# Fourth layer's gate logits from extra columns of the value and projection products

## What was changed

The gate logits are no longer formed from the transposed normed tile. With S = 1/sqrt(var + eps) of the attention's own input norm, the residual sum is t + attention + bo, and t is a constant per row plus the normed input divided by S. So gate_w (its column means subtracted) is appended as 8 columns to the weights of v, and Wo times the same to the weights of the projection; VectorE joins the parts. At the end of the feed-forward setup, the new weights and the bias term are formed once. The four waits on the logits for bank 7 are gone or replaced by waits on the residual sum (t4). The transposition, its copy, the logits product and the clip are left out of this stage. The rotation moves ahead of the step's maxima.

```diff
+        w3 = sb("w3", [P, 2, GE])            # GE = 128 + 8
+        gate_bias = sb("gate_bias", [P, E3])
+        sd1 = sb("sd1", [P, NT])
+        ag3 = take([P, NT, E3])
# ScalarE
-                act.activation(vp3[...], ps[:, 7, 0:HW]..., ACT.Copy).then_inc(l3["vs"], 1)
+                v = ps[:, 7, 0:2 * GE].rearrange("p (t x) -> p t x", t=2)
+                act.activation(ag3[:, bass.ds(2 * b, 2), :], v[:, :, C:GE], ACT.Copy)
+                for t in range(2):
+                    ins = act.activation(vp3[:, u, t, :, :]..., v[:, t, 0:C]..., ACT.Copy)
+                ins.then_inc(l3["vs"], 1)
-                row_aT(1, at)
# VectorE
+            def gate_sum(tile, attention):
+                dve.scalar_tensor_tensor(gates(r), ag3[:, r, :], sd1[:, r], attention, ALU.mult, ALU.add)
+            def gate_shift(tile):
+                dve.tensor_tensor(gates(r), gates(r), gate_bias[:, :], ALU.add)
+            def gate_scale(tile):
+                dve.tensor_scalar(gates(r), gates(r), rrs[:, u:u + 1], CLIP, ALU.mult, ALU.max)
+            link(dve.tensor_copy(w3[:, :, 0:C], mats[:, MI["v3"]:MI["o3"] + 1, :]))
+            link(dve.scalar_tensor_tensor(w3[:, 0, C:GE], ps[:, 7, 0:E3], -1.0 / C, wg[:, :], ALU.mult, ALU.add))
+            link(dve.tensor_copy(w3T, ps[:, 7, C:3 * C]))
+            link(dve.tensor_copy(w3[:, 1, C:GE], ps[:, 7, 0:E3]))
+            link(dve.tensor_copy(gate_bias[:, :], ps[:, 7, E3:2 * E3]))
+                dve.tensor_tensor(sd1[:, tiles(q)], lve[:, :], lrs[:, :], ALU.mult)      # ln_shift
                 if cur is not None:
+                    if more and s % 4 == 1:
+                        l3_rotary(b + 1)
                     dve.wait_ge(l3["sc"], ...)
                     dve.tensor_reduce(mx3[:, u, :], ...)
...
-                if at[3] is not None:
-                    row_logits(1, at)
-                if cur is not None and s % 4 == 1 and more:
-                    l3_rotary(b + 1)
                 row_stats(1, row_tile(at[9]), l3["t4"])
-                if at[3] is None:
-                    row_logits(1, at)
+                gate_shift(row_tile(at[9]))
...
+                    gate_sum(tile8, ps[:, row_banks(at, tile8)[0], C:GE])
                     row_total(tile8, ps[:, row_banks(at, tile8)[0], 0:C], tt, l3["t4"])
                 row_norm(1, row_tile(at[10]))
+                gate_scale(row_tile(at[10]))
# TensorE
+            (setup: one product with ones, two transpositions, two products of 8 columns)
-                    ins = pe.matmul(ps[:, 7, t * P:t * P + P], hq3[...], mat("v3"), ...)
+                    ins = pe.matmul(ps[:, 7, t * GE:(t + 1) * GE], hq3[...], w3[:, 0, :], ...)
-                if tile11 is not None:
-                    (wait for t4; at s % 4 == 2 wait for l3["turned"])
-                    row_aT(1, at)
...
-                row_logits(1, at, wg)
                 if tile8 is not None:
...
-                    elif not first(r, 2):
-                        pe.wait_ge(rn["lgs"], NT + r - 1)
+                    elif not first(r, 1):
+                        pe.wait_ge(l3["t4"], r)
-                    pe.matmul(ps[:, bank, 0:C], oT3[...], mat("o3"), ...)
+                    pe.matmul(ps[:, bank, 0:GE], oT3[...], w3[:, 1, :], ...)
...
-                    if tile11 is not None:
-                        pe.wait_ge(rn["lgs"], NT + tile11[0] + 1)
                     (l3_qk, l3_v)[s // 2 % 2](b + 1, 1 - s // 4)
```

More of the change, by code:

```diff
@@ L49 @@
 NG3 = N // 512
+GE = C + E3
+GATE_SETUP = 21
 VECS = ["g1", "be1", "m1", "v1", "g2", "be2", "m2", "v2", "bq0", "bk0", "bv0", "bp0",
@@ L983, in l3_vs @@
                     act.wait_ge(l3["pv"], L2_END["pv"] + b - 1)
-                act.activation(vp3[:, u, :, :, :].rearrange("p t a (h x) -> p (t a h) x", x=48)[:, :, 0:D2],
-                               ps[:, 7, 0:HW].rearrange("p (x d) -> p x d", d=D2), ACT.Copy).then_inc(l3["vs"], 1)
+                v = ps[:, 7, 0:2 * GE].rearrange("p (t x) -> p t x", t=2)
+                act.activation(ag3[:, bass.ds(2 * b, 2), :], v[:, :, C:GE], ACT.Copy)
+                for t in range(2):
+                    ins = act.activation(vp3[:, u, t, :, :].rearrange("p a (h x) -> p (a h) x", x=48)[:, :, 0:D2],
+                                         v[:, t, 0:C].rearrange("p (x d) -> p x d", d=D2), ACT.Copy)
+                ins.then_inc(l3["vs"], 1)
             def l3_step(*at):
@@ L1262, in row_norm @@
                     if not (call == 0 and first(r, 2)):
-                        dve.wait_ge(rn["aT"], n - 2)
+                        if call == 0:
+                            dve.wait_ge(rn["aT"], n - 2)
                         dve.wait_ge(rn["kept"], n - 2)
@@ L1274, in row_logits, with gates @@
                     dve.wait_ge(rn["lg"], NT * call + r + 1)
[L1275 to L1280, removed]
+                    dve.tensor_tensor(lg[:, bass.ds(r, 1), :].rearrange("p o e -> p (o e)"), ps[:, bank, HW:HW + E2], rb[:, :],
+                                      ALU.add).then_inc(rn["lgs"], 1)
+            def gates(r):
+                return sk[:, bass.ds(r, 1), :].rearrange("p o e -> p (o e)")
+            def gate_sum(tile, attention):
+                r = tile[0]
+                dve.scalar_tensor_tensor(gates(r), ag3[:, bass.ds(r, 1), :].rearrange("p o e -> p (o e)"), sd1[:, bass.ds(r, 1)],
+                                         attention, ALU.mult, ALU.add).then_inc(rn["lgs"], 1)
+            def gate_shift(tile):
+                r = tile[0]
+                dve.wait_ge(rn["lgs"], NT + 3 * r + 1)
+                dve.tensor_tensor(gates(r), gates(r), gate_bias[:, :], ALU.add).then_inc(rn["lgs"], 1)
+            def gate_scale(tile):
+                if tile is not None:
+                    r, u = tile
+                    dve.wait_ge(rn["lgs"], NT + 3 * r + 2)
+                    dve.tensor_scalar(gates(r), gates(r), rrs[:, u:u + 1], CLIP, ALU.mult, ALU.max).then_inc(rn["lgs"], 1)
             def l2_step(*at):
@@ L1439, in ff_step @@
                                   ALU.mult).then_inc(ff["y"], 1)
+            w3T = lg[:, 0:2 * C // E2, :].rearrange("p t e -> p (t e)")
+            link(dve.tensor_copy(w3[:, :, 0:C], mats[:, MI["v3"]:MI["o3"] + 1, :]))
+            dve.wait_ge(pe_setup, 2)
+            link(dve.scalar_tensor_tensor(w3[:, 0, C:GE], ps[:, 7, 0:E3], -1.0 / C, wg[:, :], ALU.mult, ALU.add))
+            link(dve.tensor_copy(w3T, ps[:, 7, C:3 * C]))
+            assert chain[0] == GATE_SETUP, chain
+            dve.wait_ge(pe_setup, 3)
+            link(dve.tensor_copy(w3[:, 1, C:GE], ps[:, 7, 0:E3]))
+            link(dve.tensor_copy(gate_bias[:, :], ps[:, 7, E3:2 * E3]))
             dve.wait_ge(rt["idx"], 1)
@@ L1960, in ff_step @@
                 ins.then_inc(ff["down"], 1)
+            pe.matmul(ps[:, 7, 0:E3], cst("ones"), wg[:, :], start=True, stop=True)
+            pe.transpose(ps[:, 7, C:2 * C], mat("o3"), ident)
+            pe.transpose(ps[:, 7, 2 * C:3 * C], rbias[:, 1, :], ident).then_inc(pe_setup, 1)
+            pe.wait_ge(setup, GATE_SETUP)
+            for i in range(2):
+                ins = pe.matmul(ps[:, 7, E3 * i:E3 * i + E3], lg[:, i * C // E2:(i + 1) * C // E2, :].rearrange("p t e -> p (t e)"),
+                                w3[:, 0, C:GE], start=True, stop=True)
+            ins.then_inc(pe_setup, 1)
             ff_xT(0, 0, 0)
@@ L1977, in l3_v @@
                 for t in range(2):
-                    ins = pe.matmul(ps[:, 7, t * P:t * P + P], hq3[:, u, t * P:t * P + P], mat("v3"), start=True, stop=True)
+                    ins = pe.matmul(ps[:, 7, t * GE:(t + 1) * GE], hq3[:, u, t * P:t * P + P], w3[:, 0, :], start=True, stop=True)
                 ins.then_inc(l3["v"], 1)
@@ L1997, in l3_step @@
                 cur, prev2, prev3 = at[0], at[2], at[3]
-                tile8, tile11 = row_tile(at[8]), row_tile(at[11])
+                tile8 = row_tile(at[8])
                 if cur is not None:
@@ L2051, in l3_step @@
                             pe.wait_ge(l3["vs"], L2_END["vs"] + b + 2)
-                    pe.matmul(ps[:, bank, 0:C], oT3[:, r2 * P:r2 * P + P], mat("o3"), start=True, stop=True).then_inc(l3["proj"], 1)
+                    pe.matmul(ps[:, bank, 0:GE], oT3[:, r2 * P:r2 * P + P], w3[:, 1, :], start=True, stop=True).then_inc(l3["proj"], 1)
                 if cur is not None and s == 1 and has_batch(k + 1):
```

## The computation

```python
def _ln_t(v, eps=1e-05):
    m = jnp.mean(v, axis=-1, keepdims=True); s = jnp.var(v, axis=-1, keepdims=True)
    return (v - m) / jnp.sqrt(s + eps)

def _L3_attn_ref(x, Wq, Wkv, Wo, bo, Wpre, Wpost):        # N=256, DIM=128, H=8, DH=16
    q = x @ Wq.T
    k, v = jnp.split(x @ Wkv.T, 2, axis=-1)
    q = q * cos + rotate_half(q) * sin
    k = k * cos + rotate_half(k) * sin
    dots = einsum('bhid,bhjd->bhij', q, k) * scale
    dots = einsum('bhij,gh->bgij', dots, Wpre)
    attn = softmax(dots); attn = einsum('bhij,gh->bgij', attn, Wpost)
    return einsum('bhij,bhjd->bhid', attn, v) @ Wo.T + bo

# layer 4
t = t + _L3_attn_ref(_ln_t(t), ...)
gates = _ln_t(t) @ gate_w                                  # 128 x 8
# clip(gates, 1e-10), 8 Sinkhorn iterations, top 256 tokens of each expert, expert products, scatter
```

## Baseline

| what | us |
|---|---|
| median of three runs | 1171.17 (1167.64 to 1172.10) |
| profiled execution, its own time | 1169.31 |
| profiled execution, its span | 1167.5 |
| PE busy in the span | 866.0 (74%) |
| DVE busy | 728.8 (62%) |
| ACT busy | 626.6 (54%) |
| POOL (GpSimd) busy | 550.1 (47%) |

### One profiled run, no edit

The page is one execution under the profiler, slowest core; times in us unless marked ns, Lnnn a source line. Parts: engine busy times, 40 slices in busy tenths (PEclk is TensorE's granted clock), DMA queues, the critical chain, the costliest instruction groups (busy, mean ns, idle before and its releaser), DMA issues. The chain is left out here.

```text
span 1167.5 us, 22927 instructions
## 1 busy us (share of the span) xinstructions
PE 866.0 (74%) x7344; PEld 661.8 (57%) x7344; DVE 728.8 (62%) x1640; ACT 626.6 (54%) x1934; POOL 550.1 (47%) x594
## 2 busy tenths in 40 slices
PE   4778876994999999993007662899898999999417
PEld 2555555773666666662004541777777777777313
DVE  6999983775577777775930001576666666655675
ACT  4899984773787777782002121455555555545100
POOL 4888881565122222221026874566566565554101
PEclk9999997997799999996557776899999999999557
DMA  8600000000000000004012336000000000000202
GB/s 272 170 0 0 0 2 1 1 1 1 1 1 2 0 0 0 0 2 139 5 30 59 55 42 145 18 2 2 1 1 0 0 0 0 1 2 1 72 1 77
DMA packets 44275, 32.25 MB, mean 28 GB/s; under 512 B 2902, under 2 KB 41078, under 8 KB 44214
## 3 DMA queue, kind: packets, MB, share of 16 engines
q1 hardware_dynamic: 38311, 27.00, 7.9%
q0 software_dynamic: 5808, 4.46, 2.8%
q10 hardware_dynamic: 96, 0.03, 0.0%
HBM read 18.56 MB, written 12.86 MB: 27 GB/s over the span
## 5 line engine op out<-in xcount | busy, mean ns | idle before, releaser
L1011 ACT ACTIVATE arena<-ps,arena 128x256 f32<-128x256 f32 x256 | 117.7, 472 | 26.2 <-PE ps L2036 19.8
L2036 PEld LDWEIGHTS ps<-arena 128*128 128x128 f32 x1024 | 120.8, 192 | 15.1 <-issue 12.3
L2036 PE MATMUL ps<-arena 128*128 128x128 f32 x1024 | 128.6, 279 | 0.6 <-DVE wdn L1532 0.6
L2008 PE MATMUL ps<-arena,wdn 128*128 128x256 f32 x512 | 123.1, 384 | 2.3 <-POOL wdn L674 2.3
L928 ACT ACTIVATE arena<-ps,arena 128x256 f32<-128x256 f32 x256 | 118.0, 484 | 4.1 <-DVE arena L1297 3.5
L697 POOL TENSOR_TENSOR arena<-wpost,arena 128x512 f32<-128x512 f32 x64 | 66.5, 1040 | 107.0 <-DVE arena L1517 107.0
L1512 DVE TENSOR_REDUCE arena<-ps 128x4 f32<-128x1024 f32 x64 | 78.2, 1222 | 50.4 <-PE ps L2008 50.4
L2008 PEld LDWEIGHTS ps<-arena,wdn 128*128 128x128 f32 x512 | 94.6, 193 | 13.9 <-POOL wdn L674 2.8
L1297 DVE TENSOR_REDUCE arena<-ps 128x4 f32<-128x1024 f32 x64 | 78.1, 1221 | 16.8 <-PE ps L1865 16.5
L1002 ACT ACTIVATE wdn<-ps 128x512 f32<-128x512 f32 x64 | 38.2, 597 | 81.9 <-PE ps L2036 81.8
L590 POOL TENSOR_TENSOR big<-ra,const 128x128 f32 (+1 forms) x64 | 31.0, 484 | 104.3 <-DVE ra L1266 104.3
(11 more groups left out here) (307 smaller groups left out, 2189.6 us busy)
## 6 DMA issues: line engine op xcount, KB each, us to landing
rows_d<-big SPq DMA_DIRECT2D x2, 2048.0 KB, 8.7
big<-sums_d SPq DMA_DIRECT2D x4, 768.0 KB, 8.8
big<-in_x SPq DMA_DIRECT2D x4, 512.0 KB, 8.5
sums_d<-wdn SPq DMA_DIRECT2D x1, 2048.0 KB, 10.5
sums_d<-tt SPq DMA_DIRECT2D x1, 2048.0 KB, 15.6
out<-wdn SPq DMA_DIRECT2D x8, 256.0 KB, 2.1
arena<-in_wup SPq DMA_DIRECT2D x8, 170.5 KB, 2.4
wdn<-in_wdn SPq DMA_DIRECT2D x1, 1360.0 KB
```

Source lines behind the costliest of these rows:

```text
L1011: act.activation(p3[:, u, h, :], ps[:, 2 * u + h // 2, (h % 2) * HW:(h % 2 + 1) * HW], ACT.Exp, bias=mx3[:, u, h:h + 1], accum_out=sm3[:, ...
L2008: ins = pe.matmul(ps[:, 2 * u + t // 2, (t % 2) * HW:(t % 2 + 1) * HW], qx3[:, bu, 4 * c4 + t, :, :].rearrange("p h q -> p (h q)"), qk3[:, ...
L2036: pe.matmul(ps[:, 4 + kt, t * P:(t + 1) * P], p3[:, pc % 2, t, kt * P:kt * P + P], mix3[:, pc % 2, t, :], start=True, stop=True).then_inc( ...
```

## A guess before measuring

TensorE was taken to bound the stage. Removed products and waits, 39.7 us scaled to 44, less about 5 for overlap, plus 4 at the end, less 3 for late VectorE and under 1 for setup, gave 1131 us, range 1117 to 1147.

## On the chip

Run time went down by 3.8%.

The changed kernel takes 1127.16 us (median of 4 runs, 1122.3 to 1127.74), the kernel before 1171.63 us in the same comparison. The ratio is 0.9619, 95% interval [0.959, 0.9648]: 3.8% faster.

The account below looks back on a forecast made before the run.

Parts of the forecast that it names:

- Ended waits: TensorE's idle time before q and k (6.7 us), v (4.6), projection (11.4) and transposition (2.4) ends, over 320 us.
- the projection's wait ends: Projection's 11.4 us wait for the shuffle ends: q and k come 0.8 us sooner, rotation runs while VectorE awaited scores.
- Products left out: Transposition (7.4 us busy) and logits product (7.2) leave TensorE's stream over 320 us; overlap takes off about 5 us.
- Late VectorE: VectorE, busier at about 75%, is late now and then on steps with the layer norm's sums: 3 us lost.
- End of the stage: Last and draining tiles no longer go through transposition, copy and logits product: 4 us gained.
- Setup and wider products: New weights' setup falls where engines wait for the routing, under 1 us; 8 columns are added to 136-column products.
- The other side: Rotation ahead delays maxima, exponentials and head mix; each image loses about 3 us, wins 2.8: about 1174 us; slower: 0.02.

## Review

### Why the prediction was right, and where it was off

The forecast was 1131 us with a range of 1117 to 1147; 1127.16 was measured. The forecast was that TensorE bounds the attention's steps, so that the change is worth what it takes from TensorE's stream and waits. That holds. The main cause of the measured outcome is that TensorE no longer waits in its stream for the rotation's shuffle and for the gate's chain through ScalarE and VectorE in the shared PSUM bank. The steps (from the first to the last product of the head mix) went from 331.9 to 293.9 us. A variant that runs the same number of products as the kernel before, without those waits and without the new wait of the changed kernel, needs 294.0 us. The whole account of the steps, from runs:

| term | us |
|---|---|
| the kernel before | 331.9 |
| ended waits | -37.9 |
| transpositions and logits products left out | -8.0 |
| new wait of attention times v for the copied channels | +7.9 |
| the changed kernel | 293.9 |

Step by step:

- **Ended waits: right mechanism, too small.** The forecast summed the idle times listed before the projection, v, q and k and the transposition, 25.1 us in 320, and scaled them to 27.8. As idle time that is what ended (29.2 to 1.4 us in the variant above), but it is worth 37.9 us. The listed idle time is not all that a wait costs, as the rotation moved ahead alone in the kernel before shows: it ended 13.2 us of TensorE's idle time (29.2 to 16.0), but the steps became 17.5 us shorter. The rest was booked as busy: the groups of products overlap at their ends when they follow without a wait (with the channels copied early a head mix starts at 856.25 us and takes 2.05, and the v products start at 858.13, 0.17 us before the end that the profile models for it), and after a wait this overlap is lost. The count fits: before, 56 groups of products in the steps began after a wait, in the variant 2, and 10.1 us over 54 waits is 0.19 us each. A smaller error went the other way: the scaling took 16 images at 22.2 us, where the steps' mean is 331.9/63 x 4 = 21.1, since an image with the channel transpositions is longer than one without.
- **Why the projection's wait ends: one of two reasons holds.** The forecast said that q and k come sooner and that the rotation runs while VectorE waits for the scores. With q and k sooner but the rotation in its old place the wait stayed at 11.4 us; with the rotation moved and q and k as late as before it was gone. The place of the rotation ended it.
- **Products left out: mis-sized.** 14.6 us of busy time were scaled to 16 and cut by 5 for an overlap of a third, which leaves 11. With the wait for the channels taken away, putting the products back cost 8.7 us in the time and 8.0 in the steps. So about half of the 15.8 us that the profile books for these products is overlap.
- **Late VectorE: mis-sized, and in another place.** Put at 3 us "on steps with the layer norm's sums", for a VectorE that is busier. It cost 7.9 us, once in two images in a step two to three behind those sums: the moved rotation holds the maxima, these the exponentials, and these ScalarE's copy of the channels for which attention times v waits. With the rotation back behind the maxima and every added VectorE operation kept, no such wait is there; copying the channels ahead of the exponentials removed it too (1127.16 to 1120.39 us).
- **End of the stage: right.** 4 us forecast, 3.7 measured (14.9 to 11.2 us from the last head mix to the first Sinkhorn sum).
- **Setup and wider products: right.** The setup doesn't show, and the eight columns book 5 ns per product (275 to 280), 0.6 us in all. VectorE went from 65% to 77% busy in the steps, 75% was forecast, and is not what bounds them: with the channels copied early TensorE is idle for 1.7 of 286.0 us.
- **The other side**, a rotation ahead of the maxima that costs as much as it gives: its mechanism came, its price didn't. Moved ahead alone the rotation made the kernel 18.6 us faster. Before, VectorE waited 1.1 to 1.6 us for the scores in that step, so most of the rotation (2.1 us) filled a wait. With the new gate the scores are ready sooner and that wait is 0.4 to 1.0 us, so in the changed kernel most of the rotation delays the maxima (by 1.55 us in the step looked at). This is where the 7.9 us come from: 0.5 us per image, where about 3 were feared.

The errors had opposite signs (ended waits 10 too small, products 3 and VectorE 5 too favourable), so the sum came out closer than its terms, which is luck. The steps and the drain make 41.7 of the 44.5 us; the other 2.8 lie outside them, where single executions differ by as much, and no run explains them. Of the two parts, the gate without the moved rotation took the kernel from 1170.55 to 1137.22 us and the moved rotation without the new gate to 1151.94; together they give 44.5 us and not 51.9, because the new wait grows once TensorE reaches it sooner (2.2 us listed with the moved rotation alone, 7.5 with both). Both parts of the gate's chain went at once: no run kept the chain and gave it a bank of its own, so what the sharing of the bank costs and what the chain costs stay one figure.

### What to carry to other kernels

When one engine bounds a stage, a small chain that leaves it and comes back (product, copy, product, clip, release of a bank) costs it more than its products: here the chain's end alone made the steps 29.1 us shorter, of which 8 are products and about 21 waits. A shuffle that came late cost another 17.5 us. Folding the chain's result into columns of products that run anyway removed it for 0.6 us of booked time on the bounding engine, and the 41 us of small operations that another engine got didn't show. After such a change look at once for the first wait that the faster engine runs into; here one copy moved ahead gave 6.8 us more.

### What the runs showed of the hardware that was not expected

The end of a wait shortens the time by more than the idle time listed for it. In the kernel with the channels copied early and the products put back without their waits, TensorE's idle time in the steps is 1.4 us (294.0 - 292.6) against 29.2 before, 27.8 less with the same number of products, but the steps are 37.9 us shorter. The other 10.1 us stood as busy time. The Trainium skill's page "Perfetto Trace Analysis", section "Per-instruction lifecycle: what the profiler-reported window actually captures", says that the end of a TensorE instruction is estimated from its size and not observed; the numbers here agree with that.

VectorE operations took longer where GpSimd ran beside them. The rotation's second multiplication, with both inputs in SBUF, had a median of 1418 ns before and of 693 ns after, with the same shape. Before, it started 0.18 us after a GpSimd operation of 1.06 us (L674) and ended 0.54 us after it:

```profile
865.51 1.06 POOL L674 TENSOR_TENSOR wdn<-arena,wpre 128x512 f32<-128x512 f32 x1
865.69 1.42 DVE L1483 TENSOR_TENSOR arena<-arena,const 128x512 f32<-128x512 f32 x1
```

At its new place none runs beside it. With the rotation put back it took 1.42 us again, 0.19 us after the start of such an operation. The new gate operations on 128x8 elements show the other side (min/median/max ns, first and last start, forms, in the changed kernel):

```profile
L1299 DVE TENSOR_TENSOR sk<-sk,gate_bias x32: 155/486/541, 777.2 to 1044.1; 128x8 f32<-128x8 f32 x16, 128x8 f32 x16
```
```profile
L1305 DVE TENSOR_SCALAR sk<-sk,rrs x32: 219/228/1110, 784.9 to 1045.1; 128x8 f32<-128x8 f32 x16, - x16
```

One of the long ones began 0.04 us after a GpSimd operation of 1.05 us and ended 0.02 us after it:

```profile
851.09 1.05 POOL L681 TENSOR_TENSOR wdn<-arena,wpre 128x512 f32<-128x512 f32 x1
851.13 1.03 DVE L1305 TENSOR_SCALAR sk<-sk,rrs  x1
```

The Trainium skill's page "SBUF — State Buffer", section "SBUF: two separate sides", describes a pair of ports that VectorE and GpSimd take by an exclusive lock for a whole instruction; the traces agree with it, and no run here moved GpSimd's work to test it. In the steps the four new kinds of VectorE operation booked 41.3 us (16.7 + 13.6 + 6.0 + 5.0) against 4.5 for the clip. The time didn't show them: with the channels copied early TensorE is idle for 1.7 of 286.0 us of the steps.
